# A cross network in three layers on 8 cores: the last tile's state sum as four accumulating matmuls, layer 3's first half one tile earlier, and uneven quarters

## The edit

Three things change. The last tile's sum in `x2` is no longer formed: `sum_d_last` multiplies GpSimd's two folded halves and the two accumulators with x0 one after the other and adds the four products in PSUM. GpSimd's last fold to 128 columns, VectorE's `fold_last`, and the 40 warming matmuls ahead of the last `sum_d` are gone. Layer 3's first half comes in after step (5, 2) instead of (6, 2), and the sum of its quarters after (5, 6) instead of (6, 6). The quarters hold 8, 9, 11 and 11 fields instead of 10, 10, 10 and 9, each has a semaphore of its own, and VectorE and ScalarE wait for the quarter that they read.

```diff
--- before.py
+++ after.py
@@ -59,7 +59,7 @@
 V_OPS = [sum(PIECES[i][1] for _, i in V_STEPS[:k]) for k in range(len(V_STEPS) + 1)]
 RING = 3
 W2_LOADS = [(i, min(i + 2, NG)) for i in range(0, NG, 2)]
-WARM, WARM_MID, WARM_LAST, WARM_COLS = 50, 16, 40, 128
+WARM, WARM_MID, WARM_COLS = 50, 16, 128
 
 
 SHIFTED = [(0, -1), (0, 0), (0, 1), (1, -1)] + [(0, t) for t in range(2, PT)] + [(1, t) for t in range(PT)]
@@ -73,8 +73,10 @@
 STORE_AT = {(j + 1, 9): j for j in range(TILES - 1)}
 QUADS = 4
 BH = B // 2
-Y3_AT = (6, 2)
-Y3_SUM_AT = (6, 6)
+Y3_AT = (5, 2)
+Y3_SUM_AT = (5, 6)
+QUAD_F = [8, 9, 11, 11]
+QUAD_OF = [quad for r in range(max(QUAD_F)) for quad in range(QUADS) if r < QUAD_F[quad]]
 
 ADDS = [[(g, g - 1) for g in range(1, len(groups))] for groups in S_OF]
 A_TILES = [j for j in range(TILES) if "a" in KINDS[j]]
@@ -120,8 +122,6 @@
         acc = [sb(f"acc{i}", [P, CHAINS * M]) for i in range(2)]
         prod = [[sb(f"prod{i}_{g}", [P, GF * M]) for g in range(S_MAX[i])] for i in range(2)]
         first_group = sb("first_group", [P, GF * M])
-        q = sb("q", [P, M])
-
         x2 = [sb(f"x2{i}", [P, M]) for i in range(2)]
 
         xd = sb("xd", [P, TILES * BT * F1])
@@ -168,14 +168,11 @@
         s_full = sem("s_full")
         s_done = sem("s_done")
         first_sum_ready = sem("first_sum_ready")
-        fold_ready = sem("fold_ready")
-        last_x2_ready = sem("last_x2_ready")
         adds_done = [sem(f"adds_done{j}") for j in range(TILES)]
-        q_ready = sem("q_ready")
         x2_ready = sem("x2_ready")
         S_full = sem("S_full")
         S_stored = sem("S_stored")
-        y3_full = sem("y3_full")
+        y3_full = [sem(f"y3_full{quad}") for quad in range(QUADS)]
         y3_first = sem("y3_first")
         y3_summed = sem("y3_summed")
         y_stored = sem("y_stored")
@@ -296,10 +293,7 @@
 
             def sum_d(j):
 
-                if j == TILES - 1:
-                    pe.wait_ge(last_x2_ready, 1)
-                else:
-                    pe.wait_ge(x2_ready, j + 1)
+                pe.wait_ge(x2_ready, j + 1)
                 if j == 0:
                     pe.wait_ge(xd_loaded, 16)
                 if j < 2:
@@ -311,6 +305,30 @@
                     pe.matmul(Sbanks[j][part][:, 0:BT * (f1 - f0)], x2[j % 2][:, :], x[:, :, f0:f1],
                               start=True, stop=True).then_inc(S_full, 1)
 
+            def sum_d_last():
+
+                j = TILES - 1
+                products = prod[j % 2][ADDS[j][-1][0]]
+                sums = acc[j % 2]
+                ops = V_OPS[V_AT[j, V_OF[j][-1]] + 1]
+                x = xd[:, j * BT * F1:(j + 1) * BT * F1].rearrange("p (b f) -> p b f", f=F1)
+
+                def add_sum(of, first, last):
+                    for part, (f0, f1) in enumerate(S_PARTS[j]):
+                        mm = pe.matmul(Sbanks[j][part][:, 0:BT * (f1 - f0)], of, x[:, :, f0:f1], start=first, stop=last)
+                        if last:
+                            mm.then_inc(S_full, 1)
+
+                pe.wait_ge(S_stored, j)
+                pe.wait_ge(s_done, len(S_STEPS))
+                pe.wait_ge(adds_done[j], len(ADDS[j]) + 1)
+                add_sum(products[:, 0:M], True, False)
+                add_sum(products[:, M:2 * M], False, False)
+                pe.wait_ge(v_ops, ops - 1)
+                add_sum(sums[:, M:2 * M], False, False)
+                pe.wait_ge(v_ops, ops)
+                add_sum(sums[:, 0:M], False, True)
+
             def keep_warm(bank, n):
 
                 for _ in range(n):
@@ -327,10 +345,12 @@
                         pe.wait_ge(S_stored, TILES // 2)
                     if half == 1 and f in [f0 for f0, _ in S_PARTS[-1]]:
                         pe.wait_ge(S_stored, TILES + [f0 for f0, _ in S_PARTS[-1]].index(f))
-                    quad = f % QUADS
+                    quad = QUAD_OF[f]
+                    last = f == F - 1 - QUAD_OF[::-1].index(quad)
                     mm = pe.matmul(y3bank[BH * quad:BH * (quad + 1), 0:M], S[:, f, half * BH:(half + 1) * BH],
-                                   w2raw[:, cols(f, 1)], start=(f < QUADS), stop=(f >= F - QUADS))
-                mm.then_inc(y3_full, 1)
+                                   w2raw[:, cols(f, 1)], start=(f < QUADS), stop=last)
+                    if last:
+                        mm.then_inc(y3_full[quad], 1)
 
             pe.wait_ge(zeros_ready, 1)
             keep_warm(vbank[0], WARM)
@@ -350,10 +370,7 @@
                 if (j, i) == Y3_AT:
                     fields_to_y3(0)
 
-            pe.wait_ge(s_done, len(S_STEPS))
-            keep_warm(sbank[0], WARM_LAST)
-            sum_d(TILES - 1)
-
+            sum_d_last()
             fields_to_y3(1)
 
         @block.scalar
@@ -381,7 +398,7 @@
                     act.activation(S[:, f0:f1, j * BT:(j + 1) * BT], S_in(j, part), ACT.Copy).then_inc(S_stored, 1)
 
             def first_y3(half):
-                act.wait_ge(y3_full, half + 1)
+                act.wait_ge(y3_full[0], half + 1)
                 act.activation(y3s[:, half, :], y3bank[0:BH, 0:M], ACT.Copy).then_inc(y3_first, 1)
 
             def wait_until_free(j, g):
@@ -469,6 +486,7 @@
 
             def sum_y3(half):
                 for quad in range(1, QUADS):
+                    dve.wait_ge(y3_full[quad], half + 1)
                     if quad == 1:
                         dve.wait_ge(y3_first, half + 1)
                     else:
@@ -502,16 +520,6 @@
                             dve.wait_ge(v_ops, V_OPS[k] + e + 1 - CHAINS)
                         op = dve.scalar_tensor_tensor(a, src, x, a, ALU.mult, ALU.add)
                     op.then_inc(v_ops, 1)
-
-            def fold_last():
-                j = TILES - 1
-                dve.wait_ge(v_ops, V_OPS[V_AT[j, V_OF[j][-1]] + 1])
-                dve.wait_ge(S_full, j - 1)
-                dve.tensor_tensor(x2[j % 2][:, :], acc[j % 2][:, 0:M], acc[j % 2][:, M:2 * M],
-                                  ALU.add).then_inc(fold_ready, 1)
-                dve.wait_ge(fold_ready, 1)
-                dve.wait_ge(q_ready, 1)
-                dve.tensor_tensor(x2[j % 2][:, :], x2[j % 2][:, :], q[:, :], ALU.add).then_inc(last_x2_ready, 1)
 
             dve.memset(xhl[F // 32 * 32:REST_ROW, :].bitcast(F32), 0.0).then_inc(gap_ready, 1)
             dve.memset(sel[F // 32 * 32:REST_ROW, :, :].bitcast(F32), 0.0).then_inc(gap_ready, 1)
@@ -537,7 +545,6 @@
                     sum_y1(Y1_AT[j, i])
                 if (j, i) == Y3_SUM_AT:
                     sum_y3(0)
-            fold_last()
             sum_y3(1)
 
         @block.gpsimd
@@ -569,10 +576,9 @@
                 p = prod[j % 2][adds[-1][0]]
                 pool.wait_ge(adds_done[j], len(adds))
                 pool.tensor_tensor(p[:, 0:HALF], p[:, 0:HALF], p[:, HALF:2 * HALF], ALU.add).then_inc(adds_done[j], 1)
+                if j == TILES - 1:
+                    return
                 pool.wait_ge(adds_done[j], len(adds) + 1)
-                if j == TILES - 1:
-                    pool.tensor_tensor(q[:, :], p[:, 0:M], p[:, M:2 * M], ALU.add).then_inc(q_ready, 1)
-                    return
                 pool.wait_ge(v_ops, V_OPS[V_AT[j, V_OF[j][-1]] + 1])
                 pool.tensor_tensor(p[:, 0:HALF], p[:, 0:HALF], acc[j % 2][:, :], ALU.add).then_inc(adds_done[j], 1)
                 if j >= 2:
```

## The program it belongs to

```python
def ref(inputs, f0, f1, f2):           # inputs 512 x 39 x 16, filters (39*39, 128), (128*39, 128) twice
    x0 = xk = inputs
    outs = []
    for W in (f0, f1, f2):
        b, f, d = x0.shape
        g = xk.shape[1]
        z = jnp.einsum('bfd,bgd->bfgd', x0, xk).reshape(b, f * g, d)
        cur = jnp.einsum('bpd,pm->bmd', z, W)
        outs.append(cur)
        xk = cur
    return jnp.sum(jnp.concatenate(outs, axis=1), axis=-1)
```

## The kernel as it stood

| what | value |
|---|---|
| time, median of 3 runs | 98.88 us (98.69 to 98.95) |
| the profiled execution's own time | 98.58 us |
| its span, slowest core (core 2) | 96.8 us |
| spans of the 8 cores | 93.4 to 96.8 us |
| TensorE busy | 89.8 us (93%) |
| VectorE busy | 67.6 us (70%) |
| GpSimd busy | 64.4 us (67%) |
| ScalarE busy | 50.7 us (52%) |
| granted clock on core 2, 10 to 12 us, 12 to 14 us | 0.50, 0.74 |
| granted clock on core 2, from 50 us to the end | 1.00 |

### One profiled run, no edit

The page is one execution under the profiler, slowest core; times in us unless marked ns, Lnnn a source line. Parts: engine busy times, 40 slices in busy tenths (PEclk is TensorE's granted clock), DMA queues, the critical chain, the costliest instruction groups (busy, mean ns, idle before and its releaser), DMA issues.

```text
span 96.8 us, 1765 instructions; the slowest of 8 cores (93.4 to 96.8 us)
## 1 busy us (share of the span) xinstructions
PE 89.8 (93%) x564; PEld 69.3 (72%) x564; DVE 67.6 (70%) x216; ACT 50.7 (52%) x159; POOL 64.4 (67%) x74
## 2 busy tenths in 40 slices
PE   5991999999999999999999999999999999999770
PEld 5971745544478888888888888888879888879450
DVE  5327625568518999799798699699692659999112
ACT  4422686060068658658658658658654465950210
POOL 1289799997003888968968968968868084698100
PEclk9999589999999999999999999999999999999999
DMA  2999999999950000000000000000000000000000
GB/s 37 197 229 265 294 322 333 316 312 350 323 195 6 0 3 0 0 3 14 7 0 3 0 0 0 0 0 0 3 0 7 0 0 7 0 3 7 0 14 7
DMA packets 3521, 7.88 MB, mean 81 GB/s; under 512 B 682, under 2 KB 1130, under 8 KB 3384
## 3 DMA queue, kind: packets, MB, share of 16 engines
q1 hardware_dynamic: 3460, 7.69, 26.9%
q10 hardware_dynamic: 52, 0.08, 0.3%
HBM read 7.67 MB, written 0.10 MB: 80 GB/s over the span
## 4 chain that ended last, share of the span: by engine, by line
PE 80%; POOL 6%; DVE 6%; ACT 3%; issue 2%; POOLq 1%; DVEq 0%; ACTq 0%
PE vbank L293 8%; PE vbank L295 8%; PE vbank L294 7%; PE l1bank L263 7%; PE sbank L291 7%; PE sbank L290 7%; PE sbank L289 7%; PE Sbank L263 6%; PE vbank L317 6%; PE l1bank L331 5%; POOL prod L564 4%; DVE acc L503 3%; PE Sbank L311 2%; PE sbank L254 2%; PE vbank L254 2%
## 5 line engine op out<-in xcount | busy, mean ns | idle before, releaser
L503 DVE SCALAR_TENSOR_TENSOR acc<-vbank,xcol,acc 128x128 f32<-128x128 f32 x168 | 46.0, 344 | 8.0 <-PE vbank L295 7.8
L408 ACT ACTIVATE prod<-sbank,xcol 128x128 f32<-128x128 f32 x128 | 36.3, 370 | 19.1 <-PE sbank L291 18.8
L564 POOL TENSOR_TENSOR prod<-prod,prod 128x512 f32<-128x512 f32 x24 | 31.0, 1291 | 12.8 <-ACT prod L408 10.0
L293 PE MATMUL vbank<-w1h,x1l 128*128 128x512 f32 (+1 forms) x37 | 15.8, 427 | 0.0
L295 PE MATMUL vbank<-w1l,x1h 128*128 128x512 f32 (+1 forms) x37 | 14.1, 381 | 0.0
L294 PE MATMUL vbank<-w1h,x1h 128*128 128x512 f32 (+1 forms) x37 | 14.1, 380 | 0.0
L554 POOL TENSOR_TENSOR w1l<-w1raw,w1h 128x512 fp32r<-128x512 f32 (+1 forms) x10 | 12.2, 1252 | 0.8 <-ACT w1h L364 0.8
L289 PE MATMUL sbank<-w1h,x1h 128*128 128x512 f32 x29 | 11.7, 404 | 0.0
L291 PE MATMUL sbank<-w1h,x1l 128*128 128x512 f32 x29 | 11.4, 393 | 0.0
L290 PE MATMUL sbank<-w1l,x1h 128*128 128x512 f32 x29 | 11.4, 392 | 0.0
L577 POOL TENSOR_TENSOR prod<-prod,acc 128x256 f32<-128x256 f32 x7 | 5.2, 740 | 6.2 <-DVE acc L503 6.2
(11 more groups left out here) (65 smaller groups left out, 120.2 us busy)
## 6 DMA issues: line engine op xcount, KB each, us to landing
w1raw<-w SPq DMA_DIRECT2D x9, 256.0 KB, 8.2
w2raw<-w SPq DMA_DIRECT2D x4, 512.0 KB, 14.5
xd<-xdiag SPq DMA_DIRECT2D x1, 1280.0 KB, 12.4
w0pair<-w SPq DMA_DIRECT2D x3, 256.0 KB, 5.4
w2raw<-w SPq DMA_DIRECT2D x1, 448.0 KB, 16.5
w1raw<-w SPq DMA_DIRECT2D x1, 192.0 KB, 8.6
xcol<-xcols SPq DMA_DIRECT2D x1, 156.0 KB, 9.3
w0pair<-w SPq DMA_DIRECT2D x1, 128.0 KB, 3.0
```

What stands on the lines that cost most here:

```text
L293: pe.matmul(out, l, wh, start=True, stop=False)
L408: op = act.activation(out[:, e * M:(e + 1) * M], sbank[k % RING][:, e * M:(e + 1) * M], ACT.Copy, scale=xcol[:, j * F + f + e:j * F + f + ...
L503: op = dve.scalar_tensor_tensor(a, src, x, a, ALU.mult, ALU.add)
L564: pool.tensor_tensor(p[:, :], o[:, :], p[:, :], ALU.add).then_inc(adds_done[j], 1)
```

## Forecast, written ahead of the run

One chain sets the end: GpSimd's last fold, x2's sum, matmuls, copies into S, layer 3's second half, the quarters' sum. Sum minus 0.1, tail minus 0.6, layer 3 up to plus 0.2: about minus 0.5, 98.4 us (97.8 to 99.2).

## Measured

The edit cost 1.0% of the run time.

| | before | after |
|---|---|---|
| time, median | 98.79 us (98.69 to 98.95) | 99.80 us (99.66 to 99.94) |
| ratio | | 1.010, 95% interval 1.0078 to 1.0122 |
| profiled execution: span of its slowest core | 96.8 us (core 2) | 97.9 us (core 3) |
| span of core 0 in the same executions | 96.5 us | 97.4 us |

The account below looks back on a forecast made before the run.

Parts of the forecast that it names:

- two halves should be ready near 88.2 us instead of 89.32: Last tile: without the quarters' sum in tile 6, VectorE and then GpSimd go on earlier; halves near 88.2 us, not 89.32.
- priced the four products: Last tile's sum: first product 0.92 us, three more about 0.67 each, 2.9 together; done near 91.1 instead of 91.23, minus 0.1.
- The rival that came true: Last tile's sum: halves no earlier, products from 89.36 to near 92.3, shorter tail, 99.4 us; chance of slower 0.18.
- The quarters: forecast 0.6 us less behind the last matmul, up to 0.2 more in layer 3: Layer 3's end: only the two long quarters' adds follow the last matmul, minus 0.6 us; longer quarters add up to 0.2.
- The warming matmuls: Ahead of the last sum: without them TensorE idles about 1 us; a fall from clock 1.00 would cost more.

## Looking back

### Why the prediction was wrong

The prediction was 98.4 us, 0.5 us faster; measured were 99.80 us, 1.0% slower (1.0078 to 1.0122).

**The main cause.** The last tile's sum as four products is longer than what it replaces, and it lies on the path that sets the end. From GpSimd's halves (its part of the last tile's sum, folded to 256 columns) to the end of the last product it took 3.01 us (89.11 to 92.12 on core 0), where the fold, the last add and one product had taken 1.90 us (89.11 to 91.01). With this sum as the only change, the kernel took 100.03 us against 99.00, a ratio of 1.0114: the whole measured loss. The folds that were left out were cheap: one add of GpSimd and one of VectorE were on the path, and the first product began 0.97 us after the halves, where it now begins 0.15 us after them. That is 0.82 us saved. The four products take 2.86 us where one took 0.93, so 1.93 us more: the first takes 0.90 us and each of the three further ones 0.66 us of TensorE. The net is the 1.11 us by which the products end later.

**The step that failed: GpSimd's "two halves should be ready near 88.2 us instead of 89.32".** The prediction priced the four products rightly (2.9 us forecast, 2.86 us from 89.26 to 92.12), and meant to pay for them by an earlier start: without the sum of layer 3's quarters in tile 6, VectorE would end that tile earlier and GpSimd could go on earlier. On core 0 the halves came at 89.11 us before, so the forecast gain there would have been the same 1.1 us. VectorE did begin its last eleven fields of tile 6 as soon as the scores were there. But the scores came 1.1 us later, and so it began at 79.79 against 79.77 us, and the halves were ready at 89.11 us in both kernels. The prediction moved the 1 us of VectorE's work to tile 5 and took it as free there. It isn't: in tile 5 the sum of the quarters stands ahead of VectorE's last eleven fields, TensorE's second step of tile 6 waits for a PSUM bank that they free, and TensorE stopped for 0.59 us, and about 0.87 us with the slower start behind the stop (that step's second matmul began at 74.47; from the matmul at 73.14 on, two steps of the 0.23 us at which matmuls followed one another would have had it at 73.60). The uneven quarters added 0.2 us to layer 3's first half (2.61 against 2.38 us) ahead of the same scores, and the two together are the 1.1 us. Before, the sum of the quarters stood in the same place of tile 6, ahead of tile 7; but tile 7 begins with two steps on ScalarE's side, which need no bank of VectorE's, and TensorE had no stop.

The test: with only the sum of the quarters moved behind VectorE's eleven fields (layer 3's matmuls left where the change put them), the stop was gone, the halves came about 0.9 us earlier (at 88.23), and the kernel took 98.66 us, a ratio to before of 0.9987 (0.9954 to 1.002). So the earlier halves were there to be had, and they pay for the products, but for no more. Earlier halves together with the old folds were not run, so it stays open whether that kernel would be faster than the one before.

**The rival that came true.** The prediction named this way to a slower end (halves no earlier, products from 89.36 to about 92.3) and gave it 99.4 us. It came out that way on core 0: products from 89.26 to 92.12. It named no reason why the halves should come no earlier. Most of the remaining 0.4 us is the next point: 0.13 us less saved behind the last matmul and 0.22 us more in layer 3's second half.

**The quarters: forecast 0.6 us less behind the last matmul, up to 0.2 more in layer 3.** Both terms have the forecast sign, and the net was mis-sized. The time from layer 3's last matmul to the last add fell from 1.28 to 0.81 us, so by 0.47: as forecast, two adds end behind it, but each add now has a semaphore of its own to wait for, and they start 0.39 us apart, where it was 0.32. Layer 3's second half took 2.71 us in place of 2.49, and its first half 0.2 us more too. With even quarters and the rest of the change left as it was the kernel took 99.82 us, the same as with uneven ones (99.80). Of the forecast net of 0.4 us nothing shows in the time.

**Layer 3's place.** In tile 5, with the sum of the quarters where the change put it, it neither gains nor loses much: with the first half and that sum back in tile 6, and TensorE kept busy ahead of the products, the ratio to before was 1.013 (1.0098 to 1.0163), against 1.010 for the change. The gain lies in where the sum stands: three steps later in tile 5 the ratio was 0.9987. But the place matters to the fold that was removed: with layer 3 in tile 5, uneven quarters and the old sum, the ratio was 1.0031 (0.9999 to 1.0063), because the later scores let VectorE's accumulators end at 90.75, after GpSimd's part at 90.41, and the old fold then waited for them (core 7).

**The warming matmuls.** The prediction expected TensorE to idle about 1 us ahead of the products and named a fall of the clock as a danger. In the changed kernel TensorE stood still 1.03 us there and the granted clock of the profiled execution stayed at 1.00 on all cores until the last matmul, so this cost nothing. It hangs on layer 3's place in tile 5: with the sum of the quarters three steps later the wait was 1.04 us and the clock stayed too. With layer 3's first half and its sum back in tile 6 the scores ended sooner, TensorE stood still for 2.1 us, and the granted clock fell to 0.50 on five of eight cores during the products and layer 3. From the first product to the last add one of the five took 7.83 us, and a core of the same execution whose clock stayed at 1.00 took 6.31 us. That kernel took 100.43 to 101.83 us, and with 32 warming matmuls 99.91 to 100.39 us; the intervals of the two ratios to before overlap (1.0126 to 1.0338 and 1.0098 to 1.0163). The two levels are those of the Trainium skill ("TensorE: Matmul & The Clock Gate", What's actually happening), which names 1.2 and 2.4 GHz as the gate's two states; the trace agrees, with 0.50 and 1.00 in whole stretches.

**Why a product costs 0.66 us.** In the trace 64 columns took 0.17 us and 256 columns 0.49 us, once products follow one another; a product has one part of each. The Trainium skill ("FP8 and Floating Point Precision", TensorE Precision Notes) says that true FP32 takes four passes through the array. An estimate from that page and the upper clock of the other one is 320 x 4 / 2.4 GHz = 0.53 us for the 320 columns of a product; a `sum_d` of all 320 columns in one part among other matmuls took 0.54 us, which agrees. The other 0.12 us would then be the price of the split into two parts; no run had these products in one part, so that is inferred and not shown.

### What to carry to other kernels

Folding a sum into the accumulating matmul removes adds from the path but puts a full product there for each term left; price both from the moment that the last operand is ready, and count an earlier start only if nothing upstream moves with it. When work of an engine is moved to an earlier place, ask which buffer it holds back there and who waits for that buffer: three steps later with the same work the kernel took 1.1 us less (98.66 against 99.80 us). Before warming matmuls are taken out, look at how long the engine would stand still without them, in each variant: here it was 1.0 us with layer 3's first half in tile 5 and 2.1 us with it in tile 6.

### What the runs showed of the hardware

A stop of TensorE of 2.1 us on all eight cores, after a long busy stretch and ahead of the last products, was followed by a granted clock of 0.50 on five of them, while three cores of the same execution kept 1.00 over the products. On the five the clock was back at 0.98 and more from 94 us on, with layer 3's matmuls running. In the changed kernel, after a stop of 1.03 us, no core of the profiled execution fell during the products.

Quarters of 8, 9, 11 and 11 fields took 2.71 us where quarters of 10, 10, 10 and 9 took 2.49 us, although the number of matmuls is the same: the times stand to one another as the longest quarters do (11 to 10 is 1.10, measured 1.09).
